# A fused two-layer attention and expert kernel: earlier identity, column biases, fillers in the waits, later loads

### What does this kernel compute?

```python
x = layernorm(x + attn0(x))      # x: 4 x 512 x 128; 16 query heads of 8, 4 key/value heads, causal
x = layernorm(x + experts(x))    # top 2 of 4 usable experts, 128 -> 704 -> 128, gated silu
x = layernorm(x + attn1(x))      # one head, query width 64, causal
x = layernorm(x + ffn1(x))       # 128 -> 512 -> 128 with a sine term, then relu

def attn0(x):
    q, k, v = x @ Wq + bq, x @ Wk + bk, x @ Wv + bv
    attn = softmax(where(causal, q @ k.T / sqrt(8), -1e10))
    out = layernorm(attn @ v) * ln_g + ln_b
    return out @ Wo + bo
```

### What does the change do?

At the start: `bq` and `bk` are loaded as columns of their own (`bqk`, semaphore `w_bias`), ahead of `wk` and behind it, and `wv`, `bv` move ahead of the row vectors. GpSimd makes the identity and its bf16 copy before the other constants. ScalarE clears its part of `q_rest` and writes the last third of the selectors before it copies x^T. TensorE waits for the identity alone before the transposes of x, runs 12 fillers after them and 12 after the projections, transposes the row vectors there, and runs 16 fillers (30 before) at the end. The loads of `f1`, `b2`, and the second layer's weights are issued behind those of `q_rest`.

```diff
@@ -106,7 +106,8 @@
 W_TURNS = 10
 N_WARM = 24
-N_HOLD = 30
+N_WAIT = 12
+N_HOLD = 16
 N_FRONT = 26
 N_BACK = 24
@@ -135,7 +136,7 @@
 X3_EARLY = 3
 OUT_AT = 17
 SIN_AT = 8
-N_VEC = 4 * NF + E + 4
+N_VEC = 4 * NF + E + 2
 def up_parts(tile):
@@ -201,7 +202,9 @@
         vecs = sb("vecs", [P, N_VEC])
         theta_c, w_real_c, w_imag_c, fb1_c = (vecs[:, NF * n:NF * (n + 1)] for n in range(4))
         gateT = vecs[:, 4 * NF:4 * NF + E]
-        bq_c, lng_c, lnb_c, bk_c = (vecs[:, 4 * NF + E + n:4 * NF + E + n + 1] for n in range(4))
+        lng_c, lnb_c = (vecs[:, 4 * NF + E + n:4 * NF + E + n + 1] for n in range(2))
+        bqk = sb("bqk", [P, 2])
+        bq_c, bk_c = bqk[:, 0:1], bqk[:, 1:2]
         bv_r = sb("bv_r", [P, KV])
         bo_r = sb("bo_r", [P, D])
         b2_r = sb("b2_r", [P, D])
@@ -292,6 +295,7 @@
         w_first = sem("w_first")
         w_qk = sem("w_qk")
+        w_bias = sem("w_bias")
         w_v = sem("w_v")
         w_sel = sem("w_sel")
         q_late_out = sem("q_late_out")
@@ -405,8 +409,8 @@
             return ap.rearrange("(a n) -> a n", a=1).to_broadcast([P, n])
-        N_FIRST, N_SMALL = 9, 7
-        Z_DOWN, Z_CONST = 2, 9
+        N_FIRST, N_SMALL = 7, 7
+        Z_IDENT, Z_IDENT_H, Z_DOWN, Z_CONST = 3, 4, 5, 10
         def final(b):
             return isinstance(b, int) and b == B - 1
@@ -499,24 +503,20 @@
             load_x(0)
             load(wq0[:], Wq0, w_qk)
+            load(bq_c, bq0.rearrange("(p a) -> p a", a=1), w_bias)
             load(wk0[:], Wk0, w_qk)
+            load(bk_c[0:KV], bk0.rearrange("(p a) -> p a", a=1), w_bias)
+            load(wv0[:], Wv0, w_v)
+            load(bv_r[:], row(bv0, KV), w_v)
             sp.wait_ge(w_pool, 1)
             load(vec_rows[4 * NF:4 * NF + E, :], gate_w[0:E, :], w_first)
-            for n, v in enumerate((bq0, ln_g, ln_b, bk0)):
+            for n, v in enumerate((ln_g, ln_b)):
                 k = 4 * NF + E + n
                 load(vec_rows[k:k + 1, 0:v.shape[0]], v.rearrange("(a n) -> a n", a=1), w_first)
             for n, v in enumerate((theta, w_real, w_imag, fb1)):
                 load(vec_rows[NF * n:NF * (n + 1), :], v.rearrange("(f p) -> f p", p=P), w_first)
-            load(wv0[:], Wv0, w_v)
-            load(bv_r[:], row(bv0, KV), w_v)
             load(bo_r[:], row(bo0, D), w_out)
             load(wo0[:], Wo0, w_out)
-            load(f1[:], fW1, w_f1)
-            load(b2_r[:], row(fb2, D))
-            load(wv1[:], Wv1)
-            for half in range(2):
-                load(wq1[:, half, :], Wq1)
-                load(wk1[:, half, :], Wk1)
             for a in range(PARTS):
                 if a < PARTS - 1:
                     sp.wait_ge(act_part, 2 * a + 1)
@@ -529,6 +529,12 @@
             for c in range(PARTS):
                 sp.dma_start(q_rest[PARTS * HD * c:PARTS * HD * (c + 1)].rearrange("p h n -> p (h n)"),
                              q_scr[1].rearrange("a d h n -> (a d) (h n)")).then_inc(q_late_in, 16)
+            load(f1[:], fW1, w_f1)
+            load(b2_r[:], row(fb2, D))
+            load(wv1[:], Wv1)
+            for half in range(2):
+                load(wq1[:, half, :], Wq1)
+                load(wk1[:, half, :], Wk1)
             for t in range(NT):
                 restack_max_first(t)
             load_x(1)
@@ -566,17 +572,19 @@
             gp = nc.gpsimd
             gp.memset(vec_rows[:], 0.0).then_inc(w_pool, 1)
+            gp.memset(ident[:], 0.0).then_inc(w_pool, 1)
+            pool.wait_ge(w_pool, 2)
+            gp.affine_select(out=ident[:], in_=ident[:], compare_op=ALU.not_equal, fill=1.0, base=0,
+                             pattern=[[-1, P]], channel_multiplier=1).then_inc(w_pool, 1)
+            pool.wait_ge(w_pool, Z_IDENT)
+            gp.tensor_copy(ident_h[:], ident[:]).then_inc(w_pool, 1)
             gp.memset(down[:, FULL::FULL + 1, :], 0.0).then_inc(w_pool, 1)
-            pool.wait_ge(w_pool, 1)
-            gp.memset(ident[:], 0.0)
             gp.memset(future_h[:], 0.0)
             gp.memset(past_h[:], 0.0)
             gp.memset(before[:], 1.0)
             gp.memset(carry[:], 0.0)
             gp.memset(vext[:], 0.0).then_inc(w_pool, 1)
-            pool.wait_ge(w_pool, 3)
-            gp.affine_select(out=ident[:], in_=ident[:], compare_op=ALU.not_equal, fill=1.0, base=0,
-                             pattern=[[-1, P]], channel_multiplier=1).then_inc(w_pool, 1)
+            pool.wait_ge(w_pool, 6)
             gp.affine_select(out=future_h[:], in_=future_h[:], compare_op=ALU.is_ge, fill=NEG, base=0,
                              pattern=[[0, 4], [-1, P]], channel_multiplier=1).then_inc(w_pool, 1)
@@ -587,8 +595,6 @@
             gp.affine_select(out=before[:], in_=before[:], compare_op=ALU.is_gt, fill=0.0, base=0,
                              pattern=[[1, E], [-1, E]], channel_multiplier=0).then_inc(w_pool, 1)
             gp.memset(vext[:, :, :, HD:HD + 1], 1.0).then_inc(w_pool, 1)
-            pool.wait_ge(w_pool, 4)
-            gp.tensor_copy(ident_h[:], ident[:]).then_inc(w_pool, 1)
             gp.memset(power[:], -0.5)
             gp.memset(spare[:, 2:3], 0.0).then_inc(y_out, 1)
@@ -826,11 +832,21 @@
                 sc.activation(actT[:, f, :], actT[:, f, :], ACT.Relu).then_inc(act_relu, 1)
-            xT_out(0)
+            act.wait_ge(w_pool, Z_IDENT)
             sc.activation(q_rest[64:P, 0:NH // 2].rearrange("p h n -> p (h n)").bitcast(FP32),
                           ident[64:P, 0:1].to_broadcast([64, NH // 4 * (S - P)]), ACT.Copy,
                           scale=0.0).then_inc(w_cleared, 1)
-            act.wait_ge(w_dve, 1)
+            act.wait_ge(w_sel, 1)
+            act.wait_ge(w_pool, Z_IDENT_H)
+            a = PARTS - 1
+            sc.activation(sel_q[:, a].rearrange("p h (c a d) -> p h c a d", c=PARTS, a=PARTS)[:, :, :, a, :],
+                          ident_h[:].rearrange("p (h d) -> p h d", h=NH).unsqueeze(2)
+                          .to_broadcast([P, NH, PARTS, HD]), ACT.Copy).then_inc(w_sel, 1)
+            sc.activation(sel_k[:, a].rearrange("p h (c a d) -> p h c a d", c=PARTS, a=PARTS)[:, :, a, :, :],
+                          ident_h[0:KV, 0:KV].rearrange("p (h d) -> p h d", h=H).unsqueeze(2)
+                          .to_broadcast([KV, H, PARTS, HD]), ACT.Copy).then_inc(w_sel, 1)
+            xT_out(0)
+            act.wait_ge(w_bias, 16 * 2)
             for a in range(2):
                 for which in range(2):
                     part(0, which, a)
@@ -1304,17 +1320,24 @@
             pe.wait_ge(w_warm, 1)
             for _ in range(N_WARM):
                 mm(ps[:, 7, 0:P], zero_h[:], zero_h[:], start=True, stop=True)
-            pe.wait_ge(w_pool, Z_CONST)
+            def fill(n):
+
+                for _ in range(n):
+                    mm(ps[:, 7, 0:P], zero_h[:], zero_h[:], start=True, stop=True)
+
+            pe.wait_ge(w_pool, Z_IDENT)
             project(0)
+            fill(N_WAIT)
             pe.wait_ge(w_qk, 16 * 2)
             project_qk(0, 0)
-            pe.wait_ge(w_first, 16 * N_FIRST)
-            tr(ps[:, 5, 0:N_VEC], vec_rows[:], ident[0:N_VEC, 0:N_VEC]).then_inc(w_pe, 1)
             project_qk(0, 1)
             pe.wait_ge(w_v, 32)
             project_v(0)
-            for _ in range(N_HOLD):
-                mm(ps[:, 7, 0:P], zero_h[:], zero_h[:], start=True, stop=True)
+            fill(N_WAIT)
+            pe.wait_ge(w_first, 16 * N_FIRST)
+            tr(ps[:, 3, NT * KV:NT * KV + N_VEC], vec_rows[:], ident[0:N_VEC, 0:N_VEC]).then_inc(w_pe, 1)
+            pe.wait_ge(w_pool, Z_CONST)
+            fill(N_HOLD)
             def first_tiles():
@@ -1870,29 +1893,30 @@
                     step(ve.scalar_tensor_tensor(th[:, 0, :], fb1_c, 0.1 / TWO_PI, th[:, 2, :], ALU.mult, ALU.add))
                     step(ve.scalar_tensor_tensor(th[:, 1, :], th[:, 6, :], 0.1, w_imag_c, ALU.mult, ALU.mult))
-            def selectors():
-                ve.memset(sel[:], 0.0).then_inc(w_sel, 1)
-                dve.wait_ge(w_sel, 1)
-                dve.wait_ge(w_pool, Z_CONST)
-                for a in range(PARTS):
-                    ve.tensor_copy(sel_q[:, a].rearrange("p h (c a d) -> p h c a d", c=PARTS, a=PARTS)[:, :, :, a, :],
-                                   ident_h[:].rearrange("p (h d) -> p h d", h=NH).unsqueeze(2)
-                                   .to_broadcast([P, NH, PARTS, HD])).then_inc(w_sel, 1)
-                    ve.tensor_copy(sel_k[:, a].rearrange("p h (c a d) -> p h c a d", c=PARTS, a=PARTS)[:, :, a, :, :],
-                                   ident_h[0:KV, 0:KV].rearrange("p (h d) -> p h d", h=H).unsqueeze(2)
-                                   .to_broadcast([KV, H, PARTS, HD])).then_inc(w_sel, 1)
+            def selectors(a):
+                ve.tensor_copy(sel_q[:, a].rearrange("p h (c a d) -> p h c a d", c=PARTS, a=PARTS)[:, :, :, a, :],
+                               ident_h[:].rearrange("p (h d) -> p h d", h=NH).unsqueeze(2)
```

(19 more changed lines are left out.)

### Where does the old version spend its time?

The page is one execution under the profiler, slowest core; times in us unless marked ns, Lnnn a source line. Parts: engine busy times, 40 slices in busy tenths (PEclk is TensorE's granted clock), DMA queues, the critical chain, the costliest instruction groups (busy, mean ns, idle before and its releaser), DMA issues.

```text
span 511.5 us, 8229 instructions
## 1 busy us (share of the span) xinstructions
PE 480.6 (94%) x3132; PEld 352.4 (69%) x3141; DVE 356.4 (70%) x897; ACT 243.0 (47%) x401; POOL 84.3 (16%) x123
## 2 busy tenths in 40 slices
PE   7978988999999999999999999999999889999985
PEld 4743327889854467889854567889854477899865
DVE  5389746549965588669955688679955668654677
ACT  4373765440047757630047757530058627530364
POOL 7256321000002222000003211000004111000111
PEclk9879999999999999999999999999999989999999
DMA  2720321600000014010000015000000000000000
GB/s 78 212 112 5 102 54 47 129 2 0 1 5 1 0 28 115 15 42 1 1 5 0 1 28 122 8 21 2 1 4 1 1 1 2 0 22 1 1 1 21
DMA packets 15710, 15.26 MB, mean 30 GB/s; under 512 B 4257, under 2 KB 14312, under 8 KB 15384
## 3 DMA queue, kind: packets, MB, share of 16 engines
q1 hardware_dynamic: 15128, 11.86, 9.5%
q0 software_dynamic: 544, 2.88, 1.6%
HBM read 11.73 MB, written 2.82 MB: 28 GB/s over the span
## 4 chain that ended last, share of the span: by engine, by line
PE 70%; DVE 17%; ACT 6%; issue 4%; POOL 2%; DMA 1%; SPq 0%; POOLq 0%; DVEq 0%; ACTq 0%
PE ps L1207 13%; PE ps L996 8%; PE ps L997 8%; PE ps L998 8%; DVE negmax L1624 7%; PE ps L1136 7%; PE ps L1110 6%; PE ps L1042 5%; ACT hidT L751 3%; PE ps L1038 2%; PE ps L1299 2%; POOL ln_s L618 1%; PE ps L1014 1%; PE ps L1273 1%; PE ps L1224 1%
## 5 line engine op out<-in xcount | busy, mean ns | idle before, releaser
L1624 DVE TENSOR_REDUCE negmax<-ps 128x2 f32<-128x768 f32 (+3 forms) x88 | 96.8, 1124 | 17.9 <-PE ps L1042 16.4
L751 ACT ACTIVATE hidT<-ps 128x1024 f32<-128x1024 f32 x80 | 78.8, 1028 | 44.3 <-PE ps L1110 44.1
L1207 PE MATMUL ps<-down,hidT 128*128 128x128 f32 x768 | 97.7, 275 | 0.0
L1207 PEld LDWEIGHTS ps<-down,hidT 128*128 128x128 f32 x768 | 94.7, 191 | 1.5
L1732 DVE TENSOR_TENSOR hidT<-silu,ps 128x512 f32<-128x512 f32 x88 | 59.3, 684 | 38.4 <-PE ps L998 31.8
L782 ACT ACTIVATE silu<-ps 128x512 f32<-128x512 f32 x88 | 52.2, 597 | 54.2 <-PE ps L998 54.1
L618 POOL TENSOR_TENSOR ln_s<-ln_s,power 128x1 f32<-128x1 f32 (+2 forms) x33 | 23.8, 720 | 313.4 <-DVE ln_s L1571 244.2
L996 PE MATMUL ps<-x_hi,up_hi 128*128 128x512 f32 x176 | 70.8, 402 | 2.0 <-DVE x_lo L1686 1.1
L998 PE MATMUL ps<-x_hi,up_lo 128*128 128x512 f32 x176 | 68.7, 390 | 0.0
L997 PE MATMUL ps<-x_lo,up_hi 128*128 128x512 f32 x176 | 68.7, 390 | 0.0
L1042 PE MATMUL ps<-kstack,q_rest 96*128 96x256 bf16 (+2 forms) x192 | 51.8, 337 | 0.0
(11 more groups left out here) (257 smaller groups left out, 722.6 us busy)
## 6 DMA issues: line engine op xcount, KB each, us to landing
q_rest<-q_scr SPq DMA_DIRECT2D x12, 288.0 KB
hidT<-in_L_ffn_w POOLq DMA_DIRECT2D x2, 1408.0 KB, 9.7
down<-in_L_ffn_w SPq DMA_DIRECT2D x4, 320.0 KB, 4.1
q_scr<-qparts SPq DMA_DIRECT2D x12, 96.0 KB, 2.2
xin<-in_L_attn_x SPq DMA_DIRECT2D x4, 256.0 KB, 3.5
q_head<-q_scr SPq DMA_DIRECT2D x9, 96.0 KB
kstack<-k_scr SPq DMA_DIRECT2D x27, 32.0 KB
out<-y SPq DMA_DIRECT2D x3, 256.0 KB, 2.3
```

The costliest lines, as they stand in the source:

```text
L751: sc.activation(probs[:, slot(n), :].rearrange("p (a n) -> p a n", a=2), ps[:, pair:pair + 2, :], ACT.Exp, scale=SCALE0).then_inc(act_exp, 1)
L1207: last = mm(ps[:, DOWN_BANKS[t], cols(e)], hidT[:, EXPERT_TILES[e][j], cols(t)], down[:, e * (FULL + 1) + j, :], start=(e == 0 and j == 0) ...
L1624: ve.tensor_reduce(negmax[:, qt, h0:h0 + 2 * hn].rearrange("p (a h) -> p a h", a=2), ps[:, pair:pair + 2, 0:hn * n].rearrange("p a (h n) - ...
```

### What were the times without the change?

| | |
|---|---|
| median of 3 runs | 512.98 us (511.98 to 513.17) |
| the profiled execution: time, span | 513.24 us, 511.5 us |
| TensorE busy (3132 matmuls) | 480.6 us, 94% |
| VectorE, ScalarE, GpSimd busy | 356.4, 243.0, 84.3 us |
| mean granted TensorE clock | 0.986 |

### What happened to the run time?

New time over old: 0.9921, so faster.

The changed kernel takes 508.82 us (median; 506.84 to 510.99) against 512.98 us before (511.98 to 513.88): ratio 0.9921, 95% interval 0.9896 to 0.9947, that is 4.2 us less, where 1.2 us was forecast. The profiled execution took 506.84 us, the shortest of the five, with a span of 505.1 us.

A forecast was written before the change was run, and what follows sets the result against it. Before the first score tiles TensorE was taken as the gate, its fillers setting the stack products' start. An earlier q projection, the moved bias transpose and fewer fillers gave 1.0 to 1.2 us, moved loads zero: 511.8 us, range 509.8 to 513.4.

The forecast's parts named there:

- The identity frees TensorE early, and fillers hold the q projection to a gain of 1.0 us.: TensorE's start: transposes of x from about 3.8 us, fillers until 6.2; q projection 1.0 us earlier instead of 1.5.
- The stack products start 1.0 to 1.2 us earlier, near 15.2 us.: TensorE after the projections: earlier q, bias transpose moved (0.3 us) and 28 fillers for 30 (0.2 us) sum to this.
- The clock can't be sized; it is worth 1 us near 20 us if its drop goes away, and the gain can be eaten if it shifts.: Half-speed clock amid the stack products: some 1 us more gained if fillers remove the drop; a shift can eat the gain.
- The fillers, not the data, set the start, and what counts is when TensorE's queue gets through.: Before the stack products: hold fillers end at 16.29 us, the last parts of k were ready at 14.19 us.
- The moved loads count zero.: 0.5 MB of loads moved back into the full DMA stretch; weights' load starts about as much earlier, so zero.
- The strongest way to slower, that the moved loads delay the weights' landing.: First exponentials: expert weights land later, ScalarE is late, low clock stays longer, 514.6 us; chance of slower 0.11.

### Why was the prediction wrong?

The main cause of the 4.2 us: two chains of work meet at TensorE's first score unit, and the change moves both forward. On TensorE's own, fillers close the gaps in which it idled ahead of the projections, so these run at full rate and the stack products start 5.45 us earlier. On that of the transfers, q's parts are ready sooner and find SyncE's queue free of the moved loads, so the expert weights land 3.59 us earlier (24.07 us); behind that landing stand ScalarE's first row copy of the maxima and the transfer that brings this row to the score unit. Before, TensorE came last there and waited for no transfer (35.38 us); after, it waits 2.04 us for the row and starts at 30.05 us. Of these 5.33 us, 4.83 reach the first copy of the attention output. Neither part alone gives the gain: fillers alone, added to the kernel before, 513.44 us (ratio 1.0013, 95% interval 0.9988 to 1.0037); everything but the closed gaps, 511.64 us (0.9990, 0.9973 to 1.0007); everything but the moved loads, 510.96 us (0.9966, 0.9944 to 0.9988), under half of it; all, 508.82 us (0.9921, 0.9896 to 0.9947).

The forecast was 1.2 us less, to 511.8 us. It failed where it sized TensorE's start by lengths taken at half rate, and where it counted the moved loads as nothing:

- **The identity frees TensorE early, and fillers hold the q projection to a gain of 1.0 us.** Right in kind; it measured 1.40 us (7.20 to 5.80 us), since x^T was copied by 5.56 us and the fillers ended near 5.8 us instead of the 6.2 reckoned.
- **The stack products start 1.0 to 1.2 us earlier, near 15.2 us.** This step failed; they started at 10.77 us. I had taken the lengths of before as given: q projection 2.05 us, a filler 0.11 us. Those were TensorE's lengths at half rate. After the change the same projection took 1.08 us and a filler 0.07 us. The 5.45 us are 1.40 of earlier start, 2.89 between the start of q and the end of v (5.78 to 2.89 us; 0.23 of it is the row transpose moved out), and 1.16 behind v. The evidence was in the trace before: its 128-column hold fillers took 0.11 us each, and at 23.48 us 12 stack products of 128 columns took 0.83 us, 0.07 us each.
- **The clock can't be sized; it is worth 1 us near 20 us if its drop goes away, and the gain can be eaten if it shifts.** The drop shifted by about 3 us (19.5 to 22.9 us before, 22.6 to 26.0 after) and ate nothing there, as TensorE stood idle a little later and waited 2.04 us for the row of maxima. I looked at the drop that the granted-clock column shows and not at the stretch ahead of it, where that column reads 1.00 while the lengths say half rate. In all five traced kernels with fillers in the gaps the q projection took 1.08 to 1.10 us, in all three with a gap left 2.04 to 2.05 us. The levels are 1.2 and 2.4 GHz. The Trainium skill, page "TensorE: Matmul & The Clock Gate", section "What's actually happening", says that throttled is the default state and activity releases it; the traces agree, as the 24 zero matmuls at the start took 2.74 us, 0.11 us each, before and after the change. When the rate rises, differs: it was about 16 us in the kernel before, about 24 us with only a 0.8 us gap left in the changed kernel, about 14.5 us with two gaps left there, about 5.8 us or sooner with the gaps closed.
- **The fillers, not the data, set the start, and what counts is when TensorE's queue gets through.** True of the kernel before, whose chain of waits ran through TensorE, but only as long as the other chain was not last. Fillers alone brought the stack products from 16.22 to 12.74 us and gained nothing: the weights landed at 27.05 us as against 27.66, TensorE waited 2.89 us for the row behind them, and the 0.91 us gained at the first score unit were gone again by the second row copy (40.03 against 40.11 us), with the granted clock at 0.50 until about 43 us. In six of the eight kernels traced TensorE waited there for the row, 0.98 to 3.03 us; in the other two, the kernel before and the changed one without the fillers ahead of the q projection, it came last itself. That the landing sets the pace in those six is read from their chains of waits; a run that was to move the landing alone, by holding back the load's issue, did not move it (24.39 against 24.07 us).
- **The moved loads count zero.** This step failed too; put back alone they cost 2.3 us by the medians (ratio 0.9966, 0.9944 to 0.9988) and 1.07 us in the traces. Their issue, 0.43 us each, kept SyncE's queue busy until 10.65 us, so q's first transfer went out at 10.69 instead of 7.68 us, and the weights' load, released by these transfers, at 15.80 instead of 12.75 us. I had looked at their bytes and not at their place in the queue.
- **The strongest way to slower, that the moved loads delay the weights' landing.** The right place, with the wrong sign: the weights landed 3.59 us earlier. A later issue does not by itself mean a later landing: held back by 4.0 us, the load landed 0.32 us later, and the kernel took 509.58 us. The Trainium skill, page "Trainium Kernel Development and Optimization", section "Key Constraints", says that transfers issued from SyncE, ScalarE and GpSimd share the same 16 DMA engines and interleave; the trace agrees: with SyncE's moved loads and GpSimd's weights under way together, the share of the 16 engines was 1.08 in the changed kernel from 20 to 24 us.

What stays open: the shares of the bias columns (as rows again, 510.09 us, ratio 0.9945, 0.9924 to 0.9966, not clear of the changed kernel) and of the early identity, which no run took out alone; what each low stretch of the clock behind the landing costs, since from the landing to `uT` the traces took 24.65 to 28.47 us and no run set that clock apart; and why the weights' load of equal size took 10.4 to 13.1 us in the kernels that issue it right behind q's parts. The traces offer a candidate that no run tested: the load may have little of the DMA engines until q's rest has landed. In the changed kernel they moved 194 GB/s at a share of 0.93 from 18 to 19 us and 394 GB/s at 1.04 from 19 to 20, and GpSimd's next load, which waits for q's rest, was issued at 19.71 us; before, that was 23.20 us, 3.49 us later, much as the landing was (3.59).

### What carries over to other kernels?

Before summing the lengths of a kernel's first microseconds, compare one of them with the same matmul later in the trace: if it took twice as long, TensorE had not yet reached its full rate, and an idle gap closed with fillers may be worth more than the work moved. Then follow the second chain: here the transfers that a faster TensorE releases, and the weights behind them, set how much of its gain got through, and unrelated loads ahead of them in the issuing queue decided when they went out.

### What did the runs show of the hardware?

- The granted-clock column of the windows reads 1.00 from the start to the first drop in every trace, though the lengths show half rate there. In the changed kernel without the fillers ahead of the q projection, which left a gap of 0.8 us, it reads 1.00 from 14 to 24 us while 12 stack products, begun at 14.62 us, took 5.33 us, against 2.78 us in the changed kernel. Ahead of the first drop the lengths decide.
- TensorE without a break at work is not yet TensorE at full rate: in that same kernel it was busy from 5.62 us and rose near 24 us; in the kernel before it was busy from 7.20 us and rose near 16 us.
- A load of 1.4 MB issued 4.0 us later landed 0.32 us later (7.6 instead of 11.3 us), where the DMA engines were full anyway.
